# A transformer layer on eight cores: V of ten tiles ahead of K, norms inside larger groups

### What does this kernel compute?

```python
x = x + attn(layernorm(x))       # x: (4, 2048, 2048), f32
x = x + ffn(layernorm(x))
# attn: q = x @ Wq.T (2048 wide), k, v = x @ Wk.T, x @ Wv.T (512 wide); 4 query groups x 8 heads of 64
probs = softmax(q k^T / 8);  a_dot = probs v
a_mem = elu(q) @ memory / (elu(q) @ memory_norm)
out = a_dot * (1 - w) + a_mem * w          # w = sigmoid(memory_weight)
# ffn: silu(x @ w_gate * s_gate) * (x @ w_up * s_up) @ w_down * s_down, 8192 wide, int8 weights
```

### Which lines change?

V goes ahead of K: K of the first three quarters follows V of tiles 9, 11 and 13 and no longer 4, 8 and 12. The four K weight loads wait for three tiles more. VectorE normalizes each tile right after its own moments, and no longer after the moments of the next. The sigmoid on ScalarE comes behind the first square root, with the square root called once more behind it, and the load of tile 2 waits for the third V weight block and no longer the fourth. The squares and norms of K are regrouped accordingly. In pair 0 the fill has the whole second Q group in the first two steps. Two Q groups of the second 512 queries come in pairs 1 and 2, and pairs 19 and 20 each have one less. In pairs without memory product or ELU, norms are put inside the larger groups, and a group takes the bank that is not open. The sums for the second normalization come one pair earlier.

```diff
-LN2_STEPS = {18: (9, 11, 13, 15), 19: (2, 8, 9, 11, 13, 15), 20: (2, 8, 9, 11, 13, 15)}
+LN2_STEPS = {18: (3, 8, 9, 11, 13), 19: (3, 8, 9, 11, 13), 20: (2, 3, 8, 9, 11, 13)}
-Q1_AT = {3: (0,), 5: (1,), 8: (2,), 11: (3,), 14: (4, 5), 15: (6,), 16: (7, 8), 17: (9, 10), 18: (11,), 19: (12, 13),
-         20: (14, 15)}
+Q1_AT = {1: (0,), 2: (1,), 3: (2,), 5: (3,), 8: (4,), 11: (5,), 14: (6, 7), 15: (8,), 16: (9, 10), 17: (11, 12),
+         18: (13,), 19: (14,), 20: (15,)}
...
+def parts_of(groups):
+    return [(g, c) for g in groups for c in range(group_size(g))]
...
-def pair_groups(P):
+def pair_parts(P):
...
-    if len(big) == 1:
-        return norms + md + big + mf + ls
-    return norms + md + big[:1] + mf[0:2] + big[1:] + small + mf[2:4] + ls
+        groups = md + big[:1] + mf[0:2] + ls + big[1:] + small + mf[2:4]
+    parts = parts_of(groups)
+    n = len(parts)
+    if P in MEM_AT or P in ELU_AT:
+        return parts_of(norms) + parts
+    for at, norm in reversed(list(zip((3, 7), norms))):
+        parts.insert(at * n // 16, (norm, 0))
+    return parts
...
-KN_AT = {i: (i - 6,) for i in range(6, 14)}
-KN_AT.update({14: (8, 9), 15: (10, 11)})
+KN_AT = {11: (0, 1), 12: (2, 3), 13: (4, 5), 14: (6, 7), 15: (8, 9)}
+SQUARE_AT = KN_AT
+MAX_AT = {13: (0, 1), 14: (2, 3), 15: (4, 5)}
...
+FILL[0] = ([PARTS[0][0:8], PARTS[0][8:17]] + [PARTS[0][17 + k * 17 // 12:17 + (k + 1) * 17 // 12] for k in range(12)]
+           + [[], []])
...
+    if _c == 0:
+        _open = [b for b in range(2) if _last[b] and _last[b][1] < group_size(_last[b][0]) - 1]
+        _b = 1 - _open[0] if _open else min(range(2), key=lambda b: -1 if _last[b] is None else GI[_last[b][0]])
+        BANK[_g] = _b
+        BEHIND[_g] = _last[_b][0] if _last[_b] else None
...
+K_AFTER = {9: 0, 11: 1, 13: 2}
-    if _i % 4 == 0 and _i > 0:
-        KV += [("k", _i // 4 - 1, kc) for kc in range(4)]
+    if _i in K_AFTER:
+        KV += [("k", K_AFTER[_i], kc) for kc in range(4)]
...
-                bank = fbank[gi % 2][:]
+                bank = fbank[BANK[key]][:]
-                if c == 0 and gi >= 2:
-                    t.wait_ge(S["ffree"], gi - 1)
+                if c == 0 and BEHIND[key]:
+                    t.wait_ge(S["ffree"], GI[BEHIND[key]] + 1)
...
-            moments(1)
-            normalize(1)
-            moments(2)
-            for i in range(2, 16):
-                if i < 15:
-                    moments(i + 1)
+            for i in range(1, 16):
+                moments(i)
                 normalize(i)
-                if i >= 8:
-                    evacuate(("kn", i - 8))
+                for m in MAX_AT.get(i, ()):
+                    evacuate(("kn", m))
                 for m in SQUARE_AT.get(i, ()):
                     k_square(m)
...
-                    if P == LS_AT + 1 and k == 8:
+                    if P == LS_AT and k == 13:
                         ln2_scale(0)
...
-                g.wait_ge(S["apply"], kc + 1)
+                g.wait_ge(S["apply"], kc + 4)
                 g.dma_start(out=wk[:, kc, :], in_=wkt_d[kc], single_packet=True).then_inc(S["wk%d" % kc], 16)
...
                 if i == 2:
-                    y.wait_ge(S["wv3"], 16)
+                    y.wait_ge(S["wv2"], 16)
```

More of the change, by code:

```diff
@@ L61, in pair_groups @@
     ls = [("ls", 0, 0), ("ls", 0, 1)] if P == LS_AT else []
-    before = Q1_AT.get(P - 1, ())
     norms = [("qn", P + 1, 0)] if 1 <= P <= 14 else [("kn", 15)] if P == 0 else []
-    norms += [("qn", j, 1) for j in before[-1:]]
+    norms += [("qn", j, 1) for j in Q1_AT.get(P - 1, ())[-1:]]
+    js = Q1_AT.get(P, ())
     if P >= F_FROM:
@@ L68, in pair_groups @@
         f = ffn_groups(0)[at:at + 4]
[L69 to L76, removed]
-    if len(big) == 1:
-        return norms + md + big + mf + ls
-    return norms + md + big[:1] + mf[0:2] + big[1:] + small + mf[2:4] + ls
+        groups = md + f[0:1] + mf[0:2] + f[1:3] + mf[2:4] + f[3:4]
+    elif P == 0:
+        return parts_of(norms + [("q", 1, 0), ("q", 2, 0), ("qn", 1, 0)])
+    else:
+        big = [("q", P + 2, 0)] if P < 14 else []
+        big += [("q", j, 1) for j in js]
+        small = [("qn", js[0], 1)] if len(js) == 2 else []
+        groups = md + big[:1] + mf[0:2] + ls + big[1:] + small + mf[2:4]
[6 more added lines that the diff above has]
+    return parts
 def ffn_groups(b):
@@ L88, in ffn_groups @@
     return out
-KN_AT = {i: (i - 6,) for i in range(6, 14)}
-KN_AT.update({14: (8, 9), 15: (10, 11)})
[L94 to L100, removed]
+KN_AT = {11: (0, 1), 12: (2, 3), 13: (4, 5), 14: (6, 7), 15: (8, 9)}
+SQUARE_AT = KN_AT
+MAX_AT = {13: (0, 1), 14: (2, 3), 15: (4, 5)}
+PRO_KN = [("kn", m) for m in range(10)]
+POST = [("kn", 10), ("kn", 11), ("k", 3, 0), ("k", 3, 1), ("k", 3, 2), ("q", 0, 0), ("kn", 12), ("kn", 13),
+        ("k", 3, 3), ("kn", 14), ("qn", 0, 0)]
+Q_FIRST = [("q", 0, 0)]
+PARTS = [pair_parts(P) for P in range(32)]
+PAIRS = [[g for g, c in p if c == group_size(g) - 1] for p in PARTS]
 FFN = [ffn_groups(0), ffn_groups(1)]
@@ L109, with steps_of @@
 MI = {m: i for i, m in enumerate(MEM_AT.values())}
-def steps_of(groups):
-    parts = [(g, c) for g in groups for c in range(group_size(g))]
+def steps_of(parts):
     n = len(parts)
     return [parts[k * n // 16:(k + 1) * n // 16] for k in range(16)]
-FILL = [steps_of(p) for p in PAIRS]
+FILL = [steps_of(p) for p in PARTS]
+FILL[0] = ([PARTS[0][0:8], PARTS[0][8:17]] + [PARTS[0][17 + k * 17 // 12:17 + (k + 1) * 17 // 12] for k in range(12)]
+           + [[], []])
+BANK = {}
+BEHIND = {}
+_last = [None, None]
+for _g, _c in (parts_of(PRO_KN + [g for g in POST if g[0] in ("kn", "qn")]) + [x for p in PARTS for x in p]
+               + parts_of(FFN_ORDER)):
+    if _c == 0:
[3 more added lines that the diff above has]
+        BEHIND[_g] = _last[_b][0] if _last[_b] else None
+        _last[_b] = [_g, 0]
+    else:
+        _last[BANK[_g]][1] = _c
 DONE = [[g for g, c in FILL[P][k] if c == group_size(g) - 1] for P in range(32) for k in range(16)]
@@ L300, in part @@
                 kind = key[0]
-                gi = GI[key]
-                bank = fbank[gi % 2][:]
+                bank = fbank[BANK[key]][:]
                 n = group_size(key)
-                if c == 0 and gi >= 2:
-                    t.wait_ge(S["ffree"], gi - 1)
+                if c == 0 and BEHIND[key]:
+                    t.wait_ge(S["ffree"], GI[BEHIND[key]] + 1)
                 if kind in ("q", "g", "u", "d"):
@@ L380, in run_pe @@
                     group(("kn", m))
-                if i % 4 == 0:
+                if i in K_AFTER:
                     for kc in range(4):
-                        project_k(i // 4 - 1, kc)
+                        project_k(K_AFTER[i], kc)
             for key in POST:
@@ L602, in run_dve @@
                             op0=ALU.mult, op1=ALU.add).then_inc(S["csu"], 1)
-            moments(1)
-            normalize(1)
-            moments(2)
-            for i in range(2, 16):
-                if i < 15:
-                    moments(i + 1)
+            for i in range(1, 16):
+                moments(i)
                 normalize(i)
-                if i >= 8:
-                    evacuate(("kn", i - 8))
+                for m in MAX_AT.get(i, ()):
+                    evacuate(("kn", m))
                 for m in SQUARE_AT.get(i, ()):
                     k_square(m)
+            evacuate(("kn", 6))
+            evacuate(("kn", 7))
+            k_square(10)
+            k_square(11)
             evacuate(("kn", 8))
@@ L664, in run_act @@
         def run_act(a):
-            a.wait_ge(S["mw"], 16)
-            a.activation(wcol[:, 0:1], mw_s[:], AF.Sigmoid).then_inc(S["wcol"], 1)
             def root(i):
@@ L701, in gate_tanh @@
                     a.wait_ge(S["ffree"], GI[GATES[at - 1]] + 1)
-                a.activation(th[:], fbank[GI[key] % 2][:], AF.Tanh,
+                a.activation(th[:], fbank[BANK[key]][:], AF.Tanh,
                              scale=sg_s[:, 16 * qt + it:16 * qt + it + 1]).then_inc(S["th"], 1)
@@ L708, in run_act @@
             root(0)
+            a.wait_ge(S["mw"], 16)
+            a.activation(wcol[:, 0:1], mw_s[:], AF.Sigmoid).then_inc(S["wcol"], 1)
+            a.activation(stat[:, 1, 6:7], epsc[:], AF.Sqrt)
             for i in range(16):
-                if i < 15:
+                if 0 < i < 15:
                     root(i + 1)
                 tile_out(i)
+                if i == 0:
+                    root(1)
                 if i > 0:
                     kv_out(("v", i - 1))
-                    if (i - 1) % 4 == 0 and i > 1:
+                    if i - 1 in K_AFTER:
                         for kc in range(4):
-                            kv_out(("k", (i - 1) // 4 - 1, kc))
+                            kv_out(("k", K_AFTER[i - 1], kc))
             kv_out(("v", 15))
@@ L741, in run_act @@
                             gate_tanh(key)
-                    if P == LS_AT + 1 and k == 3:
```

(17 more changed lines are left out.)

### What did one profiled run look like?

The page is one execution under the profiler, slowest core; times in us unless marked ns, Lnnn a source line. Parts: engine busy times, 40 slices in busy tenths (PEclk is TensorE's granted clock), DMA queues, the critical chain, the costliest instruction groups (busy, mean ns, idle before and its releaser), DMA issues.

```text
span 2153.2 us, 30094 instructions; the slowest of 8 cores (2138.8 to 2153.2 us)
## 1 busy us (share of the span) xinstructions
PE 2062.7 (96%) x9688; PEld 855.9 (40%) x9688; DVE 804.8 (37%) x1338; ACT 786.4 (37%) x1276; POOL 505.9 (23%) x656
## 2 busy tenths in 40 slices
PE   3898999999999999999999999999999999999999
PEld 1443222223223333334444444444444444444444
DVE  5542456576686344353352122222222222222222
ACT  2334989999887777670100100000100100000100
POOL 0000216445422534444111111111111111111111
PEclk9999999999999999999999999999999999999999
DMA  8533211122213222223444444456444444444446
GB/s 201 155 85 95 37 33 30 30 40 70 50 30 118 69 79 79 69 79 139 146 151 152 156 147 156 150 178 208 149 157 149 154 153 151 156 149 155 151 153 195
DMA packets 73555, 258.65 MB, mean 120 GB/s; under 512 B 8512, under 2 KB 8768, under 8 KB 71360
## 3 DMA queue, kind: packets, MB, share of 16 engines
q0 software_dynamic: 61344, 222.98, 34.2%
q1 hardware_dynamic: 12064, 33.76, 4.5%
HBM read 169.29 MB, written 8.39 MB: 83 GB/s over the span
## 4 chain that ended last, share of the span: by engine, by line
PE 85%; DVE 6%; ACT 4%; issue 3%; DMA 2%; DVEq 0%; ACTq 0%; POOL 0%; SPq 0%; POOLq 0%
PE pf L339 66%; PE pav L368 9%; PE ps L357 6%; ACT et L734 3%; PE ps L284 3%; PE ps L274 2%; DMA ring<-x 1%; DMA q<-wvt 1%; DVE bst L433 1%; DVE rm L503 1%; DVE qm L499 1%; DVE q L491 0%; PE pav L262 0%; DVE et L447 0%; DVE bias_s L472 0%
## 5 line engine op out<-in xcount | busy, mean ns | idle before, releaser
L339 PE MATMUL pf<-q,ring 128*128 128x512 bf16 x4096 | 897.6, 380 | 4.3 <-DVE q L595 2.6
L734 ACT ACTIVATE et<-ps,bias_s 128x512 bf16<-128x512 f32 x1024 | 621.5, 706 | 125.4 <-PE ps L359 119.6
L339 PEld LDWEIGHTS pf<-q,ring 128*128 128x128 bf16 x4096 | 399.7, 98 | 492.1 <-issue 13.5
L702 ACT ACTIVATE th<-pf,sg_s 128x512 f32<-128x512 f32 x128 | 88.1, 688 | 1038.0 <-PE pf L339 1037.9
L770 POOL DMA_DIRECT2D ring<-wf x384 | 204.6, 533 | 1072.8 <-PE pf L339 1055.1
L339 PE MATMUL pf<-fused,ring 128*128 128x512 bf16 x2048 | 447.3, 379 | 0.3 <-DVE tm L510 0.3
L339 PEld LDWEIGHTS pf<-fused,ring 128*128 128x128 bf16 x2048 | 200.0, 98 | 242.9 <-issue 2.4
L368 PE MATMUL pav<-et,v_tm 128*128 128x512 bf16 x1024 | 285.5, 381 | 4.1 <-DVE fused L550 3.3
L525 DVE SCALAR_TENSOR_TENSOR sqb<-th,pf 128x512 bf16<-128x512 f32 x128 | 88.0, 687 | 432.8 <-ACT th L702 432.6
L357 PE MATMUL ps<-q,k_fm 64*128 64x512 bf16 x512 | 185.5, 385 | 23.9 <-ACT et L734 22.9
L532 DVE SCALAR_TENSOR_TENSOR fused<-pf,su_s,sqb 128x512 bf16<-128x512 f32 x128 | 96.1, 750 | 275.0 <-PE pf L339 274.6
(11 more groups left out here) (103 smaller groups left out, 1077.0 us busy)
## 6 DMA issues: line engine op xcount, KB each, us to landing
ring<-wf POOLq DMA_DIRECT2D x384, 512.0 KB, 3.4
ring<-wqt POOLq DMA_DIRECT2D x32, 512.0 KB, 5.2
ring<-x SPq DMA_DIRECT2D x11, 1024.0 KB, 8.9
q<-x SPq DMA_DIRECT2D x5, 1024.0 KB, 6.2
x1a<-xt SPq DMA_DIRECT2D x1, 4096.0 KB, 15.9
x1b<-xt SPq DMA_DIRECT2D x2, 2048.0 KB, 9.7
yt<-x1a SPq DMA_DIRECT2D x16, 256.0 KB, 4.1
yt<-x1b SPq DMA_DIRECT2D x16, 256.0 KB, 4.0
```

What stands on the lines that cost most here:

```text
L339: ins = t.matmul(bank, w, rhs, start=(c == 0), stop=(c == n - 1))
L702: a.activation(th[:], fbank[GI[key] % 2][:], AF.Tanh, scale=sg_s[:, 16 * qt + it:16 * qt + it + 1]).then_inc(S["th"], 1)
L734: a.activation(et[:, (2 * n + s) % 10, :], sbank[2 * (n % 2) + s][:], AF.Exp, bias=bias_s[:, 2 * P + s:2 * P + s + 1], scale=0.125).then_i ...
```

### How fast was the old version?

| what | value |
|---|---|
| time, median of 3 runs | 2154.11 us (2153.87 to 2157.55) |
| the profiled execution | 2154.99 us, span 2153.2 us |
| TensorE (PE) matmuls busy | 2062.7 us, 96% |
| VectorE (DVE) busy | 804.8 us, 37% |
| ScalarE (ACT) busy | 786.4 us, 37% |
| chain that ended last | PE 85%, DVE 6%, ACT 4%, issue 3%, DMA 2% |

### Did it help?

The kernel now needs 0.94% less time.

The changed kernel takes 2134.64 us (median of 4 runs, 2134.02 to 2135.59), the kernel before on the same chips 2154.43 us (2153.87 to 2157.55). The ratio is 0.9906, 95% interval 0.9888 to 0.9923: 19.8 us faster.

What follows compares the result with a forecast made beforehand. It took transfers to bound the start, exponentials and squares to delay TensorE in the pairs, and VectorE to limit the second normalization. Savings of 3 + 3 + 4 + 3 = 13 us gave 2141 us, range 2124 to 2160.

Steps and rivals of the forecast that it cites:

- Prologue, forecast 3 + 3 us: Start of the kernel: V fills TensorE's gaps while transfers bound it, 3 us; later stalls there, 3 us more.
- Pair 0, forecast nothing: First attention pair: the prediction had no term for its new fill.
- Attention pairs, forecast 4 us: Attention pairs: norms inside larger groups and two Q groups moved into pairs 1 and 2, together 4 us.
- two Q groups move into pairs 1 and 2, where TensorE has room: Pairs 1 and 2: TensorE has room for two Q groups from near the second normalization; part of 4 us.
- The step on norms: Attention pairs: a norm inside a larger group removes the 4.1 us wait for squares, scores come earlier; part of 4 us.
- Second normalization, forecast 3 us: Around it VectorE is the limit; two Q evacuations fewer, earlier moments and scale, no last-chunk wait: 3 us.
- The late last chunk: Second normalization: TensorE's 2.6 us wait for its last chunk would be gone; part of 3 us.
- The way to the slower side: Prologue: moments no longer overlap, K waits for ten V, unbroken run some 15 us later: 2162 us; chance of slower 0.17.
- The rival: Prologue: TensorE's unbroken run starts some 15 us later with the same work left: 2162 us; chance of slower 0.17.

### Why was the prediction right, and what it missed?

It forecast 2141 us, range 2124 to 2160, faster; 2134.64 us was measured against 2154.43, ratio 0.9906 (0.9888 to 0.9923). The direction was right, and so were the mechanism of the prologue, the use of norms inside larger groups and the place of the gain around the second normalization. The sum, 13 us, left out one stage, and its terms for the pairs came out together by luck.

**The main cause** is not one part: the change closes gaps of TensorE and ScalarE at three places, and the feed-forward stage behind them only carries the lead to the end. By the means of the cores the prologue brings 4.7 us (first exponential 184.8 to 180.1), pair 0 brings 5.3 us more (lead 10.0 at the start of pair 1), pairs 1 to 17 give 5.1 us back, pairs 18 to 20 around the second normalization bring 11.0 us (lead 4.9 at the start of pair 18, 15.9 at that of pair 21), and pair 21 and what follows 1.4 us, in all 17.3 us. The rest is that the latest core won 7.4 us in the prologue and not 4.7. Put back alone, each part costs time: the old prologue 7.5 us, the norms of plain pairs in front of the larger groups 7.3 us, a fill of pair 0 spread evenly over its 16 steps 6.9 us, the old place of the second normalization 5.4 us, the old Q order 3.9 us, each known to some 5 us by the intervals. In pairs 0, 18 and 21 part of the gain goes with TensorE's clock, which before fell there behind waits (last section) and which the prediction did not price.

**Prologue, forecast 3 + 3 us.** Right in mechanism and in sum. It said that the transfers bound the start, that eleven tiles with both weights land at about 80 us and that ten V groups end near 90 us. VectorE read the eleventh tile from 78.0 us, K began behind the tenth V group at 87.98 us, and with the whole old prologue back (K between the early tiles, moments ahead of a normalization, sigmoid first) the kernel was 7.5 us slower. The 80 us owe something to luck: 19.9 MB at 249 GB/s were forecast, but the two weights are 4.19 MB together as the profile counts them, and 17.10 MB had moved by 80 us, some twelve tiles with them, at a mean of 214 GB/s. The split was off too. On the slowest cores the tenth group ended at 87.98 against 89.47 us with four more tiles transposed (four times some 0.9 us; three were forecast), about 5 us and not 3; TensorE's waits behind 88 us fell from 5.4 to 3.3 us, about 2 us and not 3.

**Pair 0, forecast nothing.** This is the step that failed. The prediction named the moved Q groups but gave the new fill of pair 0 no term. It is worth about as much as the prologue (5.3 against 4.7 us by the means of the cores): with the fill spread evenly over the 16 steps pair 0 took 24.8 us instead of 18.7 and the kernel 2141.1 us. Some 2.6 us of that is a wait that the profile of before shows in ScalarE's list (2.8 us for pair 1's bias): the bias needs the norm of the next Q group, which came in the last step of the pair. An even fill with the last two steps empty took 22.2 us. The remaining 3.5 us come from a whole Q group done while the exponentials start up, and from the clock, which that group kept higher. The prediction went by TensorE's waits, where the gap ahead of pair 1 is a wait of 1.7 us for exponentials.

**Attention pairs, forecast 4 us.** The step "two Q groups move into pairs 1 and 2, where TensorE has room" was wrong: those pairs grew from 19.1 and 19.3 us to 21.1 and 21.3 us. Where nothing else holds it, a pair with one Q group of 16 matmuls runs at ScalarE's pace (19.1 us, 18.57 of 19.0 us busy in pair 20), one with two at TensorE's (21.1 to 21.3 us). The window of before from 220 to 240 us has TensorE busy for 19.00 and ScalarE for 19.39 of 20 us:

```profile
220.00:240.00 20.00, 19.00 (x86) 5.84 (x85) 8.47 (x19) 19.39 (x35) 4.85 (x5) 1.00 0.29 54
```

With the old Q order alone the kernel lost 3.9 us: the four pairs make 0.8 us of it, and pair 21 was 1.6 us longer, with a fall of the clock on seven cores (31.8 us on the eighth, 31.5 in the changed kernel). The step on norms had the right place and the wrong wait: the 4.1 us for squares are still there (4.1 us, now 5 times). What went away are the 3.3 us for the copies that free the banks of the sums, and with the norms in front again these came back (3.0 us in pairs 1 to 4) and the kernel took 2143.95 us.

**Second normalization, forecast 3 us.** Right in place, mis-sized, and its reason, VectorE as the limit, holds at most for a small part: pairs 18, 19 and 20 went from 23.4, 21.7 and 23.4 us to 19.1 us each, 11.0 us in all. In pair 18 the limit was ScalarE, which the square root and its two table loads hold for 3.23 us: before, the pair took 22.4 us on two cores, 3.3 us more than the 19.1 after, and 23.4 to 23.5 us on the six whose clock fell behind it. With the second normalization at its old place it was 23.9 us again; in pair 17, which TensorE bounds, the move cost 2.1 us. Pairs 19 and 20 fell because each lost a Q group (21.3 and 21.9 us with the group back, TensorE busy for 20.79 of 21.00 and 21.36 of 22.00 us), so VectorE can account for no more than what they took above that before, 0.4 and 1.5 us. The late last chunk cost pair 21 some 2 us, as forecast, but most of it through the clock: before, the pair took 33.4 to 33.6 us on five cores with a fall and 32.0 us on three without, after it 31.5. The Trainium skill, page "ScalarE: Activation LUTs", section "What ACT_TABLE_LOAD costs", puts a table load at about 1283 ns, with a drain of about 1380 ns beside it. The trace agrees on the first (1.28 us); the drain is not seen, since the square root starts 1.29 us after its table load did.

The two errors nearly cancel, and that is luck: 4 + 3 us were forecast for pairs 1 to 21, and 11.0 + 1.4 - 5.1 = 7.3 us measured. What is left of the difference is pair 0 and the spread of the cores.

**The way to the slower side** was K waiting for ten V, with moments no longer overlapped and the unbroken run some 15 us later with the same work left. The run did begin later, with K at 87.98 us and not 71.31, but the ten V groups had filled the gaps: TensorE was busy for 19.11 us from 40 to 60 us, before 15.69. The rival fell on "the same work left".

Left open: why pairs 8, 11 and 14 grew by 0.8, 1.1 and 0.6 us (with the norms of plain pairs in front pair 11 is at 23.2 us again, as before), and the share of the clock in pair 0.

### What carries over to other kernels?

Give every stage a term, also the short one between two long ones, and read the waits of each engine there: a wait that stands in TensorE's list as "for exponentials" was in ScalarE's list a wait for a bias that came too late. Decide for each pair which engine sets its length before moving work into it, since a stage bound by one engine by a narrow margin becomes bound by the other (19.1 to 21.3 us for one group). Look at single cores, too: a pair that takes one of two times on a core moves a median without any cause in the program. Put back every part alone and compare stage by stage: parts may need each other, as the early Q groups needed the norms inside.

### What did the runs show of the hardware?

The granted clock fell behind waits of TensorE, in the same program on some cores and not on others, and such a fall cost a pair 1.1 to 1.6 us. In pair 17 of the changed kernel TensorE is busy for 1.2 of 3 us while ScalarE does the square root. Behind that the clock stayed at 1.00 (2.4 GHz) on five cores, which took 25.8 us, and fell on three (a mean of 0.72 over 6 us, so 1.2 GHz for about half of them), which took 27.3 to 27.4 us. Cores 0 and 1:

```profile
571.72:577.72 6.00, 5.43 (x26) 1.94 (x27) 4.22 (x9) 5.22 (x10) 0.00 (x0) 1.00 0.13 25
568.87:574.87 6.00, 5.45 (x19) 1.65 (x19) 3.01 (x5) 3.98 (x7) 0.00 (x0) 0.72 0.13 26
```

In both TensorE is busy, for 26 matmuls on the one and 19 on the other. In the same way pair 0 of the changed kernel took 18.7 us on five cores and 19.9 to 20.0 us on three, pair 11 24.3 us on five and 25.4 to 25.5 on three, and pair 21 before 32.0 us on three and 33.4 to 33.6 us on five.

The start of pair 0 is where it fell on every core before: in the first 5 us of exponentials the granted clock was 0.50 on all eight, and 0.87 to 1.00 in the changed kernel, which has a whole Q group there. On the slowest cores, from some 7 us ahead of the first exponential:

```profile
183.00:193.00 10.00, 4.93 (x20) 1.23 (x18) 4.20 (x15) 5.03 (x8) 0.00 (x0) 0.78 0.99 263
```

```profile
175.00:185.00 10.00, 7.29 (x34) 2.63 (x32) 5.55 (x19) 4.51 (x7) 0.53 (x1) 1.00 0.94 204
```

From 10 us ahead of the first exponential to the end of the last, the clock records of a core fall short of the full clock by 8.3 us before and 1.9 us after (means of the eight). An upper estimate from that is that some 6 of the 17.3 us are clock. No run changes the clock alone, and the falls went with the waits that the change removed.

In the first microseconds the clock column misleads. From 20 to 40 us it has 0.63 in the changed kernel and 1.00 in the kernel before:

```profile
20.00:40.00 20.00, 6.03 (x32) 2.83 (x32) 8.49 (x16) 4.89 (x7) 1.06 (x2) 1.00 0.83 231
```

But there the clock has no record before 35.0 us, and what has no record counts as 1.00. The durations tell more: the same 16 transposes took 1.86 us first and 1.06 us later.

```profile
15.09 1.86 PE L262 MATMUL pav<-eyeb_s,et 128*128 128x128 bf16 x16 [15.09 <-DVE et L447]
...
36.82 1.06 PE L262 MATMUL pav<-eyeb_s,et 128*128 128x128 bf16 x16
```

So both kernels began at the lower clock (the changed one's first transposes took 1.86 us as well), rose to the higher one during the first V group and fell in a wait that followed: in the changed kernel one of 3.35 us for V weights, in the kernel before one of 5.61 us for a tile. In the changed kernel the V group at 39.25 us still took 5.16 us, the next one, at full clock, 3.62 us. TensorE waited for tiles again later, 2.10 us at 65.11 us among them, so little of this can have reached the end.

The Trainium skill, page "TensorE: Matmul & The Clock Gate", section "What's actually happening", has activity releasing a clock that is lower by default. The trace agrees: both kernels began at the lower clock, and the start of pair 0 kept 1.00 on five cores with more work (7.29 against 4.93 of 10 us on the slowest).
